# Three of the first chunk's seven shifted tiles loaded from memory instead of made on TensorE

## The edit

`EXPANDED` goes from 7 to 4: tiles 0 to 3 of chunk 0 are still made by TensorE, and tiles 4 to 6 are loaded, as two transfers each for the pairs (4, 5) and (6). Those loads stand behind `w0` and ahead of the fields in SyncE's queue. The products of these three tiles read `own` from PSUM and the shifted tile from SBUF, like those of the later chunks. ScalarE issues the first quarter of layer 1's weights only when the pair (4, 5) has landed. `pick` becomes narrower, and tensors of at least 128 bytes a partition are aligned to 128 bytes, the others to 32.

```diff
+ALIGN = 128
+
-EXPANDED = 7
+EXPANDED = 4
...
         def sb(name, shape, dt=fp32):
-            return ctx.enter_context(nc.sbuf_tensor(name, shape, dt))
+            align = ALIGN if 4 * math.prod(shape[1:]) >= ALIGN else 32
+            return ctx.enter_context(nc.sbuf_tensor(name, shape, dt, align_bytes=align))
...
                 sp.dma_start(w0b_raw[:, a * O:b * O], w0b[:, a * O:b * O]).then_inc(w0_here[i], 16)
-            for k in range(PAIRS):
-                if not is_expanded(0, k):
-                    load_shifted(0, k)
+            load_shifted(0, 2)
+            load_shifted(0, 3)
             load_fields(0, 0)
             load_weights(sp, w1_raw, w1, O, w1_here[0][1], 0, 1)
...
             own_to_psum(0)
+            act.wait_ge(shifted_here[2], 16 * len(ROWS0))
             load_weights(act, w1_raw, w1, O, w1_here[0][0], 0, 0)
             act.wait_ge(small_here, 64)
             evacuate0(0)
```

More of the change, by code:

```diff
@@ L3 @@
 from contextlib import ExitStack
+import math
 B, M, D = 512, 40, 16
```

## The computation

```python
prev = x                                    # (512, 40, 16)
for w, b in ((w0, b0), (w1, b1), (w2, b2)):
    h = prev.shape[1]                       # 40, then 64, 64
    wr = w.reshape(128, h, 40)
    out = einsum('bhd,bmd,ohm->bod', prev, x, wr) + b[None, :, None]
    out = relu(out)
    prev = out[:, :64]
    direct.append(out[:, 64:])
feat = concatenate(direct, axis=1).sum(-1)  # (512, 192)
y = feat @ wl.T                             # (512, 1)
```

## Baseline

| | before |
|---|---|
| median of 3 runs | 490.3 us (488.49 to 493.56) |
| the profiled execution's own time | 489.11 us |
| its span | 487.3 us |
| TensorE busy (PE) | 478.1 us, 98% |
| VectorE busy (DVE) | 443.5 us, 91% |
| GpSimd busy (POOL) | 354.9 us, 73% |
| ScalarE busy (ACT) | 318.1 us, 65% |
| read from HBM | 74.51 MB |

### One profiled run, no edit

One profiled execution on the slowest core, in us unless ns is written; L12 is line 12 of the kernel. 1 busy time (PEld: TensorE's weight loads), 2 busy tenths in 40 slices (PEclk: granted clock), 3 DMA queues, 4 the chain that ended last, 5 costly groups with the idle time before them and its releaser, 6 DMA issues.

```text
span 487.3 us, 6761 instructions
## 1 busy us (share of the span) xinstructions
PE 478.1 (98%) x2472; PEld 312.5 (64%) x2472; DVE 443.5 (91%) x333; ACT 318.1 (65%) x406; POOL 354.9 (73%) x155
## 2 busy tenths in 40 slices
PE   8999996999999999999999999999999999999998
PEld 3444564666776766677676667766666776667765
DVE  3687998999999999999999999999999999997777
ACT  1347386685966768596675959667595866759331
POOL 1070597988879698887969878796987879698710
DMA  7999963556535363653546465354555536041000
GB/s 213 260 248 237 235 213 111 162 188 189 189 115 203 103 214 124 189 189 111 190 117 192 147 189 186 102 200 123 160 178 184 181 99 192 1 140 77 0 1 0
DMA packets 23552, 74.95 MB, mean 154 GB/s; under 512 B 4191, under 2 KB 5456, under 8 KB 21472
## 3 DMA queue, kind: packets, MB, share of 16 engines
q1 hardware_dynamic: 22688, 74.13, 51.1%
q10 hardware_dynamic: 832, 0.40, 0.4%
HBM read 74.51 MB, written 0.00 MB: 153 GB/s over the span
## 4 chain that ended last, share of the span: by engine, by line
PE 78%; DMA 8%; DVE 4%; SPq 3%; issue 3%; ACT 2%; POOL 1%; DVEq 0%; ACTq 0%; POOLq 0%
PE acc L727 25%; PE acc L664 15%; PE acc L700 13%; PE acc L705 12%; PE acc L701 12%; DMA fields<-xf 5%; DVE z L334 4%; DMA w_raw<-w 2%; SPq L213 1%; POOL z_lo L481 1%; ACT prev L523 1%; SPq L256 1%; PE acc L691 1%; SPq L260 0%; ACT w_hi L633 0%
## 5 line engine op out<-in xcount | busy, mean ns | idle before, releaser
L481 POOL TENSOR_TENSOR z_lo<-z,z_hi 128x1024 fp32r<-128x1024 f32 x147 | 348.0, 2391 | 84.8 <-ACT z_hi L505 84.5
L334 DVE TENSOR_TENSOR z<-prev,fields 128x1024 f32<-128x1024 f32 (+2 forms) x224 | 365.5, 1672 | 31.4 <-ACT prev L517 16.5
L505 ACT CAST z_hi<-z 128x1024 fp32r<-128x1024 f32 x147 | 154.0, 1049 | 77.2 <-PE acc L705 38.3
L727 PE MATMUL acc<-z,w_sb 128*64 128x256 f32 x1280 | 141.7, 381 | 0.0
L700 PE MATMUL acc<-z_hi,w_hi 128*128 128x512 f32 x294 | 123.9, 421 | 3.1 <-ACT prev L523 3.1
L727 PEld LDWEIGHTS acc<-z,w_sb 128*64 128x64 f32 x1280 | 90.6, 137 | 49.9 <-issue 6.1
L701 PE MATMUL acc<-z_hi,w_lo 128*128 128x512 f32 x294 | 114.8, 390 | 0.0
L664 PE MATMUL acc<-z,w_sb 120*128 120x512 f32 x224 | 99.1, 592 | 0.0
L705 PE MATMUL acc<-z_lo,w_hi 128*128 128x512 f32 x294 | 91.2, 392 | 2.4 <-POOL z_lo L481 2.4
L523 ACT ACTIVATE prev<-acc,bias_sb 32x512 f32<-32x512 f32 x128 | 82.5, 644 | 2.5
L664 PEld LDWEIGHTS acc<-z,w_sb 120*128 120x128 f32 x224 | 42.5, 190 | 47.7 <-issue 46.0
(11 more groups left out here) (36 smaller groups left out, 62.1 us busy)
## 6 DMA issues: line engine op xcount, KB each, us to landing
shifted<-xs SPq DMA_DIRECT2D x45, 384.0 KB
fields<-xf SPq DMA_DIRECT2D x32, 512.0 KB, 5.4
fields<-xf SPq DMA_DIRECT2D x16, 1024.0 KB, 5.2
fields<-xf SPq DMA_DIRECT2D x32, 256.0 KB, 6.3
shifted<-xs SPq DMA_DIRECT2D x45, 96.0 KB
own<-xs SPq DMA_DIRECT2D x16, 192.0 KB
shifted<-xs SPq DMA_DIRECT2D x15, 192.0 KB
own<-xs SPq DMA_DIRECT2D x16, 48.0 KB
```

The lines of the kernel that those rows point to most:

```text
L334: return nc.vector.tensor_tensor(z.rearrange("p (t n) -> p t n", n=CHUNK), prev[:, None, :].to_broadcast([128, b - a, CHUNK]), slot[:, at ...
L481: nc.gpsimd.tensor_tensor(z1_lo[:, slot, :], z1[:, slot, :], z1_hi[:, slot, :].bitcast(fp32), ALU.subtract).then_inc(z1_lo_made, 1)
L505: nc.scalar.copy(z1_hi[:, n % RING1, :], z1[:, n % RING1, :]).then_inc(z1_hi_made, 1)
L727: last = nc.tensor.matmul(acc[H * h:H * (h + 1), :], w2_sb[:, j * H:(j + 1) * H], z2[:, at:at + HALF], start=g == 0 and t == a, stop=g == ...
```

## Timing with the edit

About level: a run takes 0.49% more time than it did.

The kernel with the change takes 492.1 us (median of 22 runs, 490.57 to 493.3) where the kernel before takes 489.3 us (22 runs on the same chips). The ratio is 1.0049, with a 95% interval of 1.0033 to 1.0066: slower by about 2.4 us, and inside 1%. The two medians by themselves lie 2.9 us apart; this text goes by the ratio. The profiled execution of the changed kernel, 491.05 us, is 1.07 us faster than its median, and that of the kernel before, 489.11 us, is 0.15 us faster than its own. The traces therefore show a difference of 1.94 us, less than the medians do.

The account below looks back on a forecast made before the run. TensorE is busy 98% of the steady stretch, so the opening counts only by when chunk 0's layer 1 is finished. 490.3 + 2.9 for added transfers - 0.9 returned = 492.3 us, range 488.3 to 496.0.

Parts of the forecast that it names:

- the price that was forecast for their bytes: Opening, ahead of fields and three quarters of layer 1's weights: 737 KB at about 258 GB/s cost 2.9 us.
- 0.9 us returned: After chunk 0's layer 1: small shifts of waits may return about a microsecond, entered in the sum as 0.9 us.
- The added transfers cost 2.9 us: Opening: three added tiles, 737 KB, move through full DMA engines at about 258 GB/s, costing 2.9 us.
- TensorE's saved 2.6 us turn into waiting: Chunk 0, layer 0: three removed pick matmuls, about 0.86 us each, save 2.6 us that TensorE then spends waiting.
- Layer 1's first product stays near where it was: Chunk 0, layer 1: its first product stays near its old place, needing fields and first weights whose loads stand later.
- The last weights set the end of layer 1, 2.9 us later: Chunk 0, layer 1: last weights, cast, low part and GpSimd's two low parts of products set its end, 2.9 us later.
- I see no later slack that takes it back, but about a microsecond may return: After chunk 0's layer 1: chunks 1 and 2 shift with its end; small shifts of waits may return about a microsecond.
- The other side that was named: Opening: weights' last loads do not move, TensorE's 2.6 us are saved in full, 487.7 us; no separate chance given.

Follow-up runs that it names:

- the stopped queue: Kernel before plus the 737 KB of unread loads behind layer 1's last weights, chunk 1's loads waiting for their landing; 492.81 us, ratio 1.0067.

## Afterwards

### Why the prediction was right, and where its path was not

**The main cause is 737 KB more to transfer in an opening in which the DMA engines have no room.** Three facts show it. The kernel before with nothing but these loads added, read by nobody, took 491.5 us where it takes 488.8 us without (ratio 1.0044, interval 1.0024 to 1.0065); the whole change has 1.0049 (1.0033 to 1.0066). Moved behind layer 1's last weights the same loads cost as much, 1.0046 (1.0019 to 1.0073), although layer 1 of chunk 0 then ended at 38.23 us as before: the `own` tile of chunk 2 came late instead and held up chunk 1's evacuation by 3.1 us. And the DMA engines are full from 10 to 60 us in the kernel before (their share is 1.01 to 1.06 in each 10 us; in the first 10 us it is 0.70). In both places what stood behind the added loads came late.

**Bytes, or the issuing of four more transfers?** No run varies the one without the other. SyncE took 2.8 us to issue the added transfers (4.57 to 7.35 us), nearly the price that was forecast for their bytes, and with the loads alone the last weights were issued 2.7 us later and landed 2.6 us later. Two readings speak for the bytes. In the kernel before, the last weights landed 11.3 us after their issue at 13.27 us, and the first half of `w0`, issued at 2.36 us before the engines were full, landed after 3.5 us. So the last weights waited for engines and not for an issue. And with the loads behind the weights, `own` for chunk 2 was issued 1.28 us later but its copy started 3.23 us later, which the issuing alone does not account for.

**The rest of the change.** Tensors were also aligned to 128 bytes, which was never run alone. The loads alone, without it, cost 1.0044 of the 1.0049, so within the intervals nothing is left for it to explain.

**The forecast of 492.3 us was closer than its terms, by luck.** Measured were 492.1 us. The forecast started from 490.3 us for the kernel before, the median of three runs; over 22 runs it is 489.3 us. It added 2.0 us; measured were 2.4 us by the ratio and 2.9 us by the medians. Its two terms, 2.9 us more and 0.9 us returned, were 2.35 and 0.4 us in the traces, so two misses of about half a microsecond cancel. The direction and the cause were foreseen; the agreement to 0.2 us was not.

**"The added transfers cost 2.9 us": right.** The prediction divided 737 KB by the mean rate of the neighbouring rows, 258 GB/s. The loads alone measured 0.44% of 489 us, which is 2.1 us, with 1.2 to 3.2 us as interval, so 2.9 us may be too large but is not excluded. In the profile of that kernel the weights' cast, the low parts and the end of layer 1 all moved by 2.63 us.

**"TensorE's saved 2.6 us turn into waiting": right.** Layer 0's evacuation began 2.06 us earlier (15.19 us, 17.25 before), and then TensorE stood 4.41 us for the first quarter of layer 1's weights. The times say the same: the loads alone, with all seven tiles still made on TensorE, took 491.5 us, and the changed kernel without the hold (ScalarE's wait for the loaded pair (4, 5) before it issues layer 1's first quarter of weights), which makes three fewer, took 491.2 us on the same chip (ratios 1.0044 and 1.0046).

**"Layer 1's first product stays near where it was": wrong.** It came at 22.07 us, 19.96 us before. The quarter is issued by ScalarE from 10.43 us on (4.25 us before), into engines that are full. Without the hold the first product came at 20.57 us, after the fields, so about 1.5 of the 2.1 us are the hold's. The prediction named the hold and gave it no price.

**"The last weights set the end of layer 1, 2.9 us later": not so in the profiled execution of the changed kernel.** The cast of the weights began 1.11 us later (25.82 us, 24.71 before), not 2.9. In the kernel before, the end of layer 1 came 13.53 us behind the cast, bound by GpSimd's low parts. In four profiles of variants (no hold, more fillers, loads alone, hold alone) that distance was 13.53 to 13.55 us. In the changed kernel it was 14.77 us: TensorE itself was last, with its late start and with 15.1 us instead of 13.4 us for layer 1's raw-weight products (from the first of them to the first product behind them), since its clock was down for a part of them. The forecast of the end of layer 1 was about right (2.9 us, measured 2.35) by a neighbouring path. Which path ends last in the slower executions of the changed kernel, 1.07 us and more above this one, no trace shows.

**Is the hold then a cost of its own?** Not one that could be measured. Taking the hold out of the changed kernel gave 1.0046 (1.0025 to 1.0067), no better than with it. TensorE then starts layer 1 at 20.57 us at full clock, but the fields and the last weights come later, and the end of layer 1 is at 39.96 us by the old chain. A hold added to the kernel before gave 1.0015 (0.9991 to 1.0039), which settles nothing; in its one profiled execution, 1.1 us above its median, the cast began at 26.86 us and layer 1 ended at 40.40 us, nearly as late as with the loads. Keeping the hold and filling TensorE's wait with five more matmuls whose results are dropped gave 1.0028 (1.0013 to 1.0043) and 490.3 us, against 491.2 us without the hold on the same chip. So with the hold, the idle time and the low clock behind it seem to cost about 1 us, and the order of transfers that the hold makes seems to give about as much back. That is inferred from times: the profiled execution of the kernel with fillers was the slowest of its runs and doesn't show it.

**"I see no later slack that takes it back, but about a microsecond may return": right in kind, half its size.** 2.35 us at the end of chunk 0 became 1.95 us from 123 us on. One regularity supports the reading that the opening decides all: the profiled execution's own time less the end of layer 1 of chunk 0 is 450.87 us for the kernel before and 450.46 to 450.49 us for the changed kernel and all four variants that touch only what comes ahead of that end. The kernel with the loads behind the weights has 452.75 us (454.14 us with the stopped queue), since its cost falls later. As an estimate from these figures, the median execution of the changed kernel, 492.1 us, ends layer 1 near 41.65 us, 1.1 us later than the traced one.

**The other side that was named**, 487.7 us with TensorE's 2.6 us saved in full, needed a queue with room in it. There was none: the DMA engines' share is 1.01 to 1.10 in every stretch of 10 us from 10 to 50 us, in both kernels.

### What to carry to other kernels

Work moved from an engine to a transfer is only free where the transfer has room: look at the DMA share of the stretch, not of the span. Here the span's mean was 154 GB/s and the stretch from 10 to 50 us ran at 229 to 278, with its engines full. Ask also how long the full stretch lasts, because here the same loads put further back in the full queue cost the same and only showed up at another wait. Time saved on an engine in front of a wait for data is not saved. One trace doesn't price a change of a microsecond or two: here the last weights came 2.15 us late in one execution of a kernel with no byte added, only a hold. And an experiment that reorders a queue must not add a wait to the queue itself: one such wait here left the DMA engines idle for four tenths of a 10 us stretch.

### What the runs showed of the hardware

TensorE's clock fell after an idle time of 4.41 us, and only when work had begun again. The table by stretch of the changed kernel, in steps of 5 us:

```profile
15.00:20.00 5.00, 2.66 (x7) 0.88 (x5) 2.74 (x3) 4.56 (x7) 0.00 (x0) 1.00 1.15 243
20.00:25.00 5.00, 2.93 (x5) 1.37 (x6) 2.47 (x3) 0.00 (x0) 0.00 (x0) 0.80 0.96 276
25.00:30.00 5.00, 5.00 (x12) 2.11 (x11) 3.16 (x3) 2.91 (x2) 1.78 (x1) 0.86 1.05 262
```

And TensorE's weight loads in the same kernel (start us, us), one for each pass, and two passes for each matmul here:

```profile
22.61 0.19 PEld L695 LDWEIGHTS acc<-z,w_raw 128*128 128x128 f32 x1 [0.24 <-issue]
23.09 0.34 PEld L695 LDWEIGHTS acc<-z,w_raw 128*128 128x128 f32 x1 [0.29 <-issue]
23.94 0.34 PEld L695 LDWEIGHTS acc<-z,w_raw 128*128 128x128 f32 x1 [0.52 <-issue]
24.80 0.34 PEld L695 LDWEIGHTS acc<-z,w_raw 128*128 128x128 f32 x1 [0.52 <-issue]
25.65 0.34 PEld L695 LDWEIGHTS acc<-z,w_raw 128*128 128x128 f32 x1 [0.52 <-issue]
26.45 0.19 PEld L695 LDWEIGHTS acc<-z,w_raw 128*128 128x128 f32 x1 [0.46 <-issue]
26.88 0.19 PEld L695 LDWEIGHTS acc<-z,w_raw 128*128 128x128 f32 x1 [0.24 <-issue]
```

From 23.1 to about 26.4 us the passes stand 0.85 us apart instead of 0.43: TensorE runs at 1.2 instead of 2.4 GHz. Four passes at that pace make up the 1.7 us by which layer 1's raw-weight products took longer. With 1.26 us of idle time at the same place (without the hold), 1.13 us (loads alone) and 1.52 us (hold alone) the clock stayed at 1.00. The Trainium skill, "TensorE: Matmul & The Clock Gate", section "What's actually happening", says that the array's clock is either one of these two and that it depends on how busy the array has been. The rows here agree, with passes that stand either 0.43 or 0.85 us apart, apart from the ones at the changes.

This fall, between layers 0 and 1, goes with the changed kernel's long gap, as far as means can show it: the mean granted clock is 0.993 or 0.990 in all 22 of its executions, 0.996 or more in all twelve with the fillers in the gap, and 0.996 or more in ten of the twelve without the hold.

The clock also fell once more around 82 us, in the traces of the changed kernel and of all variants but the one with the hold alone, and not in the trace of the kernel before, while the idle time ahead of it, 2.7 us, is the same in all of them. The stretch from 80 to 90 us has 0.83 in the changed kernel and 1.00 before. This fall does not belong to one kernel. A stretch of 10 us at 0.83 lowers the mean clock of 487 us by 0.0035, and of the 35 executions of the kernel before on one chip 24 have a mean of 0.996 or 0.997, one has 0.993 and ten have 1.000. What decides it in an execution is open. It cost nothing that can be seen: the 25 with a lower clock have a median of 488.9 us and the ten others 488.6 us, and in the traces the evacuation at 92.34 us before stands 2.37 us later, as much as the one at 72.57 us (2.36 us), ahead of the fall.
